# Recurrence of a state-space layer: one decay kept in SBUF, convolution in 64x64 blocks, spreads by chunk

## The chip, the cores and the metric

The kernel runs on one core of a Trainium2 chip. The metric is the time of one execution on the device, in microseconds (us). The engines are TensorE (PE in the profile, its weight loads PEld), VectorE (DVE), ScalarE (ACT), GpSimd (POOL) and the queue of SyncE (SP), which here only issues transfers. SBUF is the memory that all engines work in, PSUM the one that TensorE writes its sums to; GpSimd works in SBUF alone.

## The reference

A decoder layer on 16 sequences of 256 positions and 256 features: a state-space layer, an attention to a second input, and a mixture of 15 experts with a shared one, each added to its input and normalized. Only the first is touched:

```python
x = resid * rsqrt(mean(resid * resid) + EPS) * norm_w
skip = x @ skip_w.T
x = silu(causal_conv(x @ in_w.T, conv_w) + conv_b)       # 512 channels, 4 taps, each channel for itself
A = -exp(A_log)                                          # 512 x 16
delta = softplus(x @ Wd1.T @ Wd2_w.T + Wd2_b)
Bm, Cm = x @ WB.T, x @ WC.T                              # 16 states
# for each position l:
h = exp(delta[l][:, None] * A) * h + (delta[l] * x[l])[:, None] * Bm[l]
y[l] = (h * Cm[l]).sum(-1)
# behind the recurrence:
y = (y + x * W_D) * silu(skip)
out = resid + y @ out_w.T
```

## The kernel before

`mamba_phase` works on one sequence (here: batch b, 0 to 15) at a time. The recurrence over the 256 positions is one instruction of VectorE, `tensor_tensor_scan`, along the free axis. A batch has 512 channels with 16 states each; 128 partitions and 4 blocks of 256 positions (1024 columns) hold 512 of these 8192 pairs, so a batch takes `ITERS` = 16 steps, and the whole phase 256. Step k = 16 b + i belongs to chunk c = i // 4 of the channels (128 channels each) and group nq = i % 4 of the states. The partitions hold 32 channels times 4 states, so delta and delta * x (called dx) are needed in four copies; they are written to DRAM (`dup_rows`) and read back with the copies ("spread"), two chunks (a half, `hf`) at a time.

A step goes through four engines:

- ScalarE, `make_decay(k)` (L617 to L626): 4 activations of 128x256 write exp(a * delta) into the PSUM tile `ps_h[k % 2]`. It waits until step k - 2 is done with that tile.
- GpSimd, `make_injects(p)` (L379 to L402): one multiplication of 128x2048 makes dx * B for steps 2p and 2p + 1, into a ring of 6 steps. The program runs two such pairs ahead. The first of a batch waits for that batch's dx.
- VectorE, `scan(k)` (L791 to L804): h from the decay and the inject; into `h_pool` (SBUF) for the steps that GpSimd weighs, else in place in `ps_h`.
- `weigh(k)`: h * C, by GpSimd for steps 0, 2, 6, 8, 10 and 12 of a batch, by VectorE for the others. TensorE (`sums`) adds the states up, and VectorE multiplies by the skip branch (`gate`).

GpSimd's program in a batch is, in order: injects for steps 4 and 5, `weigh` 0, injects 6/7, `weigh` 2, injects 8/9, injects 10/11, `weigh` 6, injects 12/13, `weigh` 8, injects 14/15, `weigh` 10, injects 0/1 of the next batch, `weigh` 12 and injects 2/3 of the next.

Beside these steps the engines prepare the next batches, by fixed places in their programs: each engine's list below `for k in range(B * ITERS)` says at which step i it does what. ScalarE has, in this order, `make_decay(k + 2)` at each step, the normalization of the batch before (`rows`), the Silu session at step 2 (`silus`, L492 to L510: load of the Silu table, four Silus of the convolution, one of the skip branch, load of the exp and log table), the softplus at steps 5 to 10 (`take_delta` at 8 and 10), and the taking over of projections at steps 9 to 14 and, for the second half of the skip branch, at step 0. TensorE has the convolution (`conv`, four chunks, each four taps with a diagonal 128x128 weight matrix `conv_diag`) at step 15 of the batch ahead (one chunk) and steps 0 and 1. VectorE makes the diagonals once at the start and has `make_dx` for the next batch at steps 9 and 11. The SP queue takes its transfers in program order: for each batch the rows of B and C, save of the first half of delta and of dx, their spreads, then the second half. Only batch 0 spreads its first half by chunk (L303): delta chunk 0, dx chunk 0, delta chunk 1, dx chunk 1.

The waits are semaphore counts written out by hand: `s_decay` and `s_h` count decays and scans, `delta_dup` and `dx_dup` the spreads, `f_conv` pairs of convolution chunks.

Of the kernel before, what the change touches and what calls it, by code (L numbers as in the profile page):

```python
# [11 lines left out]
P = 128  # L12
# [14 lines left out]
JB = P // EB  # L27
ITERS = EC * NQ
# [47 lines left out]
def mamba_phase(nc, dram, X, ident, qk):  # L76
# [3 lines left out]
    with ExitStack() as ctx:  # L80
# [20 lines left out]
        conv_diag = sb("conv_diag", [P, EC, TAPS, P])  # L101
# [44 lines left out]
        ps_a, ps_b = ps("ps_a", [P, 2, L]), ps("ps_b", [P, 2, L])  # L146
        w_v, ctx_v = sb("w_v", [P, DC, D]), sb("ctx_v", [P, DC, L])
# [55 lines left out]

        def inject_count(k):
            return 1 if k == 0 else k // 2 + 2
# [20 lines left out]
        CONV_ORDER = (2, 3, 0, 1)  # L226
# [4 lines left out]
        def _(sp):  # L231
# [70 lines left out]
            def spread_chunk(to, which, c, done):  # L302
                for m in range(MB):  # L303
                    sp.dma_start(to[m * EB:(m + 1) * EB, :, c, :],
                                 dup_dram[0, which, 0].rearrange("(j e) r -> e j r", j=JB)[:, :, c * L:(c + 1) * L]
                                 ).then_inc(done, 16)
# [9 lines left out]
            for b in range(B):  # L316
# [3 lines left out]
                if b == 0:  # L320
                    sp.wait_ge(delta_saved, 16)
                    spread_chunk(delta_n[0], 0, 0, delta_first)
                    sp.wait_ge(dx_saved, 16)
                    spread_chunk(dx_n[0], 1, 0, dx_first)
                    spread_chunk(delta_n[0], 0, 1, delta_dup[0])
                    spread_chunk(dx_n[0], 1, 1, dx_dup[0])
                else:
                    spread_delta(b, 0)
                    spread_dx(b, 0)
# [43 lines left out]
        def _(g):  # L373
# [6 lines left out]
            def make_injects(p):  # L380
# [6 lines left out]
                if p == 0:  # L387
                    g.wait_ge(dx_first, 16 * MB)
                elif i % (ITERS // 2) == 0 or p == NQ // 2:
# [60 lines left out]
        def _(act):  # L450
# [41 lines left out]
            def silus(b):  # L492
# [6 lines left out]
                for n, c in enumerate(CONV_ORDER):  # L499
                    if n % 2 == 0:  # L500
                        act.wait_ge(f_conv, b * 2 + n // 2 + 1)
# [107 lines left out]

            def make_decay(k):  # L610
                if k >= B * ITERS:
                    return
                b, i = divmod(k, ITERS)
                c, nq = divmod(i, NQ)
                if k == 0:
                    act.wait_ge(delta_first, 16 * MB)
                elif i % (ITERS // 2) == 0 or k == NQ:  # L617
# [66 lines left out]
            for k in range(B * ITERS):  # L684
                b, i = divmod(k, ITERS)
                front, entry, tail = b < B - 1, b < B - 2, b > 0
                make_decay(k + 2)
                if tail and i in rows:
# [23 lines left out]
                if front and tail and i == 0:  # L712
                    take_skip(b + 1, 1)
# [2176 lines left out]
```

## Time and profile before

| | us |
|---|---|
| median of the runs | 1805.63 |
| lowest and highest run | 1804.88, 1807.55 |
| profiled execution, its own time | 1806.38 |
| profiled execution, span | 1804.5 |
| granted TensorE clock, mean | 0.957 |

Share of the span in which each engine is busy: TensorE 88%, VectorE 77%, ScalarE 64%, GpSimd 68%. The recurrence lasts from about 48 to 892 us; attention and experts follow. All times of rows are counted from the start of the span. A number in brackets behind an instruction of a timeline is the time that its engine stood idle before it, with what ended it; `x4` says that four instructions of a kind were merged into a row.

### The profile page before, as it was taken

The page shows a single profiled execution, that of the slowest core. Times are in us where ns is not written, and L with a number is a line of the kernel's source. Part 1 is how long each engine was busy: PE and PEld are TensorE (multiplying, and loading weights), DVE is VectorE, ACT ScalarE, POOL GpSimd, SP SyncE. Part 2 cuts the span into 40 slices and gives each one's busy share as a digit, 9 for nine tenths or more (in the row PEclk, how much of TensorE's full clock was granted, in tenths as well). Part 3 has the DMA queues.
Part 4 walks back from the last instruction along what each step waited for, and adds up shares of the span by engine and source line. Part 5 has one row for each costly group of instructions (what it writes and reads, how often), then busy time and mean ns, then how long its engine had stood idle before and what let it go on. Part 6 is the DMA issues. An engine that isn't in the chain of part 4 may idle for free. (4 is left out here: it accounts for less than half of the span.)

```text
span 1804.5 us, 36407 instructions
## 1 busy us (share of the span) xinstructions
PE 1585.0 (88%) x10812; PEld 1146.2 (64%) x10813; DVE 1393.7 (77%) x2238; ACT 1145.9 (64%) x2735; POOL 1225.1 (68%) x894
## 2 busy tenths in 40 slices
PE   8788988888888888885668999998899999999997
PEld 6455554545554555552335666665678999999986
DVE  7899999999999999999956888997533333333388
ACT  4888888888888898887535666665422333333325
POOL 1999999999999999999836788883420344344300
PEclk9999999999999999997868999998999999999999
DMA  8656665545656554556246877553132888888662
GB/s 239 162 116 140 142 153 125 122 116 120 144 138 153 118 119 119 128 135 146 56 125 153 224 205 213 178 162 112 57 132 95 270 277 279 276 276 279 202 263 94
DMA packets 211424, 296.19 MB, mean 164 GB/s; under 512 B 26637, under 2 KB 123283, under 8 KB 209076
## 3 DMA queue, kind: packets, MB, share of 16 engines
q1 hardware_dynamic: 192884, 258.62, 53.4%
q0 software_dynamic: 9888, 27.80, 4.2%
q10 hardware_dynamic: 8512, 8.05, 1.6%
q8 instruction: 70, 1.15, 0.3%
q14 instruction: 70, 0.57, 0.1%
HBM read 225.79 MB, written 70.10 MB: 164 GB/s over the span
## 5 line engine op out<-in xcount | busy, mean ns | idle before, releaser
L801 DVE TENSOR_TENSOR_SCAN ps_h<-ps_h,inject 128x1024 f32<-128x1024 f32 x160 | 365.3, 2283 | 20.4 <-ACT ps_h L625 18.6
L400 POOL TENSOR_TENSOR inject<-common,bc_n 128x2048 f32<-128x2048 f32 x63 | 285.9, 4550 | 44.0 <-issue 44.0
L400 POOL TENSOR_TENSOR inject<-dx_n,bc_n 128x2048 f32<-128x2048 f32 x64 | 290.7, 4557 | 0.0
L625 ACT ACTIVATE ps_h<-common,a_neg 128x256 f32<-128x256 f32 x512 | 212.3, 462 | 78.5 <-DVE hc L814 68.4
L625 ACT ACTIVATE ps_h<-delta_n,a_neg 128x256 f32<-128x256 f32 x512 | 213.0, 461 | 31.7 <-DVE hc L814 23.2
L409 POOL TENSOR_TENSOR h_pool<-h_pool,bc_n 128x1024 f32<-128x1024 f32 x96 | 227.3, 2368 | 0.0
L1605 ACT ACTIVATE expT<-ps_t 128x512 f32<-128x512 f32 x256 | 149.0, 598 | 118.2 <-PE ps_t L2091 110.4
L801 DVE TENSOR_TENSOR_SCAN h_pool<-ps_h,inject 128x1024 f32<-128x1024 f32 x96 | 218.9, 2280 | 5.8 <-PE ps_y L991 2.0
L1762 DVE TENSOR_REDUCE neg_max<-ps_s 128x2 f32<-128x512 f32 x256 | 173.5, 682 | 60.1 <-PE ps_s L2080 58.7
L2733 PE MATMUL ps_uh<-s_xT,arena 128*128 128x128 f32 x1760 | 214.6, 276 | 0.3 <-DVEq L2660 0.3
L2733 PEld LDWEIGHTS ps_uh<-s_xT,arena 128*128 128x128 f32 x1760 | 205.3, 192 | 0.7 <-issue 0.7
L814 DVE TENSOR_TENSOR hc<-ps_h,bc_n 128x1024 f32<-128x1024 f32 x160 | 195.7, 1223 | 5.8
L2445 POOL DMA_INDIRECT token_results<-common,e_y_row x82 | 80.1, 976 | 176.5 <-DVE common L2587 176.5
L2576 DVE SCALAR_TENSOR_TENSOR common<-ps_uh,arena,common 128x128 f32<-128x128 f32 x220 | 67.3, 347 | 161.4 <-PE ps_yy L2742 158.5
L2470 ACT ACTIVATE common<-ps_uh,arena 128x128 f32<-128x128 f32 x220 | 68.7, 363 | 169.7 <-PE ps_uh L2733 169.7
L1562 POOL DMA_INDIRECT slot_rows<-X,slot_of x96 | 94.2, 981 | 46.9 <-issue 24.7
L2742 PE MATMUL ps_yy<-e_down,common 128*128 x440 | 113.4, 380 | 0.0
L991 PE MATMUL ps_y<-h_pool,sel 128*32 128x256 f32 x768 | 61.3, 392 | 51.9 <-POOL h_pool L409 51.9
L991 PE MATMUL ps_y<-hc,sel 128*32 128x256 f32 x1280 | 98.7, 391 | 6.7 <-DVE hc L814 6.7
L2742 PEld LDWEIGHTS ps_yy<-e_down,common 128*128 128x128 f32 x440 | 75.4, 191 | 5.8
L2104 PE MATMUL ps_o<-expT,V 128*32 128x256 f32 x1024 | 73.9, 408 | 0.2 <-ACT expT L1605 0.2
L991 PEld LDWEIGHTS ps_y<-h_pool,sel 128*32 128x32 f32 x768 | 20.9, 110 | 81.2 <-POOL h_pool L409 72.0
(344 smaller groups left out, 3426.6 us busy)
## 6 DMA issues: line engine op xcount, KB each, us to landing
arena<-in_fc1T SPq DMA_DIRECT2D x110, 512.0 KB, 4.2
common<-dup_rows SPq DMA_DIRECT2D x120, 256.0 KB, 5.8
bc_n<-bc_rows SPq DMA_DIRECT2D x64, 256.0 KB, 4.6
delta_n<-dup_rows SPq DMA_DIRECT2D x64, 256.0 KB, 4.4
dx_n<-dup_rows SPq DMA_DIRECT2D x64, 256.0 KB, 7.6
arena<-slot_rows SPq DMA_DIRECT2D x110, 136.0 KB, 3.0
arena<-token_results SPq DMA_DIRECT2D x8, 1536.0 KB, 18.2
dup_rows<-delta SPq DMA_DIRECT2D x32, 256.0 KB, 3.6
```

The lines of the kernel that those rows point to most:

```text
L400: nc.gpsimd.tensor_tensor(inject[:, at:at + 2, :, :], dx_n[c // 2][:, None, :, c % 2, :].to_broadcast([P, 2, JB, L]), bc_n[b % 2][:, 0, nq ...
L409: nc.gpsimd.tensor_tensor(h_pool[:, n % 2, :, :], h_pool[:, n % 2, :, :], bc_n[b % 2][:, 1, i % NQ:i % NQ + 1, :].to_broadcast([P, JB, L]) ...
L625: last = nc.scalar.activation(ps_h[k % 2][:, j, :], delta_n[c // 2][:, j, c % 2, :], ACT.Exp, scale=a_neg[:, c, nq, j:j + 1])
L801: nc.vector.tensor_tensor_scan(out.rearrange("p j t -> p (j t)"), ps_h[k % 2][:, :, :].rearrange("p j t -> p (j t)"), inject[:, k % RING, ...
L814: nc.vector.tensor_tensor(hc[:, n % HCS, :, :], ps_h[k % 2][:, :, :], bc_n[b % 2][:, 1, i % NQ:i % NQ + 1, :].to_broadcast([P, JB, L]), AL ...
L991: last = nc.tensor.matmul(ps_y[c % 2][j * EB:(j + 1) * EB, 0, :], sel[:, :], part[:, j, :], start=False, stop=stop)
L1562: g.indirect_dma_start(out=slots_dram, out_offset=bass.IndirectOffsetOnAxis(ap=slot_of[:, j, t:t + 1], axis=0), in_=X[:, t, :], in_offset= ...
L1605: nc.scalar.activation(expT[:, h % (2 * HG), :, :], ps_t[h % 2][:, :, :], ACT.Exp).then_inc(h_exp, 1)
L1762: nc.vector.tensor_reduce(neg_max[:, b % 2, :, h], ps_s[h % 2][:, :, :], AXX, ALU.max, negate=True).then_inc(h_max, 1)
L2445: g.indirect_dma_start(out=y_dram, out_offset=bass.IndirectOffsetOnAxis(ap=y_row[:, t % ROWS:t % ROWS + 1], axis=0), in_=y[j][:, 0, :], in ...
L2733: last = nc.tensor.matmul(ps_h[j % 2][:, c, :], w1[j % R][:, k, c * P:(c + 1) * P], xT[j % 2][:, k, :], start=(k == 0), stop=(k == DC - 1))
L2742: last = nc.tensor.matmul(ps_y[j % 2], aT[j % 2][:, k, :], w2[:, bass.ds(e, 1), k, :], start=(k == 0), stop=(k == FEC - 1))
```

## The change

- Of step 5 of each batch but the first, the decay is no longer written into `ps_h[1]` but into a new SBUF tile `decay_kept`, by `keep_decay` at step 1, ahead of the Silu session of step 2. The scan of step 5 reads it there. Counts on `s_decay` change for steps 4 and 5.
- The spread of the first half goes by chunk in every batch, with waits on `delta_first` and `dx_first` for chunk 0 and on `delta_dup[0]` and `dx_dup[0]` for chunk 1.
- The rows of `in_w` and of the convolution's weights are reordered on the host, so that `conv` uses 64x64 diagonal blocks: channels of partitions 0 to 63 go to `ps_a` and those of 64 to 127 to `ps_b`. All four chunks are now done at step 0, and the Silus wait for all of them.
- The second half of the skip branch is taken by ScalarE at step 15 of the batch ahead in place of step 0.

```diff
+HP = P // 2
-        conv_diag = sb("conv_diag", [P, EC, TAPS, P])
+        conv_diag = sb("conv_diag", [P, EC, TAPS, HP])
+        decay_kept = sb("decay_kept", [P, JB, L])
...
+        KEPT = 5
+
+        def kept(k):
+            return k >= ITERS and k % ITERS == KEPT
+
+        def decay_count(k):
+            b, i = divmod(k, ITERS)
+            return k + 2 if b > 0 and i == KEPT - 1 else k if kept(k) else k + 1
...
-                if b == 0:
-                    sp.wait_ge(delta_saved, 16)
-                    spread_chunk(delta_n[0], 0, 0, delta_first)
-                    sp.wait_ge(dx_saved, 16)
-                    spread_chunk(dx_n[0], 1, 0, dx_first)
-                    spread_chunk(delta_n[0], 0, 1, delta_dup[0])
-                    spread_chunk(dx_n[0], 1, 1, dx_dup[0])
-                else:
-                    spread_delta(b, 0)
-                    spread_dx(b, 0)
+                if b >= 1:
+                    sp.wait_ge(s_decay, (b - 1) * ITERS + ITERS // 2)
+                sp.wait_ge(delta_saved, 16 * (b * 2 + 1))
+                spread_chunk(b, delta_n[0], 0, 0, delta_first)
+                if b >= 1:
+                    sp.wait_ge(s_inject, inject_count((b - 1) * ITERS + ITERS // 2 - 1))
+                sp.wait_ge(dx_saved, 16 * (b * 2 + 1))
+                spread_chunk(b, dx_n[0], 1, 0, dx_first)
+                spread_chunk(b, delta_n[0], 0, 1, delta_dup[0])
+                spread_chunk(b, dx_n[0], 1, 1, dx_dup[0])
...
-                if p == 0:
-                    g.wait_ge(dx_first, 16 * MB)
-                elif i % (ITERS // 2) == 0 or p == NQ // 2:
+                if i == 0:
+                    g.wait_ge(dx_first, 16 * MB * (b + 1))
+                elif i in (NQ, 2 * NQ):
                     g.wait_ge(dx_dup[c // 2], 16 * MB * (b + 1))
...
-                for n, c in enumerate(CONV_ORDER):
-                    if n % 2 == 0:
-                        act.wait_ge(f_conv, b * 2 + n // 2 + 1)
+                act.wait_ge(f_conv, b * 2 + 2)
+                for c in range(EC):
...
+            def keep_decay(b):
+                c, nq = divmod(KEPT, NQ)
+                act.wait_ge(delta_dup[0], 16 * MB * (b + 1))
+                act.wait_ge(s_h, (b - 1) * ITERS + KEPT + 1)
+                for j in range(JB):
+                    last = nc.scalar.activation(decay_kept[:, j, :], delta_n[c // 2][:, j, c % 2, :], ACT.Exp,
+                                                scale=a_neg[:, c, nq, j:j + 1])
+                last.then_inc(s_decay, 1)
+
             def make_decay(k):
-                if k >= B * ITERS:
+                if k >= B * ITERS or kept(k):
                     return
...
                 make_decay(k + 2)
+                if tail and i == 1:
+                    keep_decay(b)
...
-                if front and tail and i == 0:
-                    take_skip(b + 1, 1)
+                if entry and i == 15:
+                    take_skip(b + 2, 1)
...
-                    nc.vector.tensor_scalar(conv_diag[:, c, k, :], ident[:, :], conv_w[:, c, k:k + 1], None,
-                                            ALU.mult)
+                    for at in (slice(0, HP), slice(HP, P)):
+                        nc.vector.tensor_scalar(conv_diag[at, c, k, :], ident[at, at], conv_w[at, c, k:k + 1], None,
+                                                ALU.mult)
...
             def scan(k):
-                v.wait_ge(s_decay, k + 1)
+                v.wait_ge(s_decay, decay_count(k))
+                decay = decay_kept if kept(k) else ps_h[k % 2]
...
-                    out.rearrange("p j t -> p (j t)"), ps_h[k % 2][:, :, :].rearrange("p j t -> p (j t)"),
+                    out.rearrange("p j t -> p (j t)"), decay[:, :, :].rearrange("p j t -> p (j t)"),
...
-                    pe.wait_ge(f_skip_raw, b * 2 + n // 2 + 1)
+                    pe.wait_ge(f_skip_raw, b * 2 + 2)
                 for k in range(TAPS):
-                    last = nc.tensor.matmul((ps_b if c // 2 else ps_a)[:, c % 2, :], conv_diag[:, c, k, :],
-                                            xin[:, c, k:k + L], start=(k == 0), stop=(k == TAPS - 1))
-                if n % 2:
-                    last.then_inc(f_conv, 1)
+                    for c in range(2):
+                        to = slice(c * HP, (c + 1) * HP)
+                        for at, dst in ((slice(0, HP), ps_a), (slice(HP, P), ps_b)):
+                            last = nc.tensor.matmul(dst[to, n, :], conv_diag[at, n * 2 + c, k, :],
+                                                    xin[at, n * 2 + c, k:k + L], start=(k == 0),
+                                                    stop=(k == TAPS - 1))
+                last.then_inc(f_conv, 1)
...
-                if front and i in (0, 1):
-                    conv(b + 1, i + 1)
-                if front and i == 1:
-                    conv(b + 1, 3)
+                if front and i == 0:
+                    conv(b + 1, 0)
+                    conv(b + 1, 1)
...
+    def by_halves(a):
+
+        return a.reshape(2, 2, 2, HP, -1).transpose(1, 2, 0, 3, 4).reshape(EI, -1)
...
-        "in_wT": i["L0_attn_in_w"].T, "skip_wT": i["L0_attn_skip_w"].T,
-        "conv_w": col(i["L0_attn_conv_w"][:, 0, :]), "conv_b": col(i["L0_attn_conv_b"]),
+        "in_wT": by_halves(i["L0_attn_in_w"]).T, "skip_wT": i["L0_attn_skip_w"].T,
+        "conv_w": col(by_halves(i["L0_attn_conv_w"][:, 0, :])), "conv_b": col(i["L0_attn_conv_b"]),
```

## Rows read from the trace of the kernel before

**Rows 1.** Waits of VectorE, 100 to 820 us: us in total, times, longest.

```profile
DVE ps_h L801 <- ACT ps_h L625: 16.9, 13, 1.3
...
DVE ps_h L801 <- POOL inject L400: 1.3, 1, 1.3
```

**Rows 2.** Timeline of VectorE: start, us, line, instruction, idle time before it.

```profile
81.92 0.69 DVE L788 TENSOR_TENSOR dx<-ps_a,u 128x512 f32<-128x512 f32 x1 [0.15 <-ACT delta L546]
...
102.67 2.28 DVE L801 TENSOR_TENSOR_SCAN h_pool<-ps_h,inject 128x1024 f32<-128x1024 f32 x1
...
119.19 2.30 DVE L801 TENSOR_TENSOR_SCAN ps_h<-ps_h,inject 128x1024 f32<-128x1024 f32 x1 [1.30 <-ACT ps_h L625]
...
135.06 0.68 DVE L788 TENSOR_TENSOR dx<-ps_a,common 128x512 f32<-128x512 f32 x1
...
171.57 2.30 DVE L801 TENSOR_TENSOR_SCAN ps_h<-ps_h,inject 128x1024 f32<-128x1024 f32 x1 [1.30 <-ACT ps_h L625]
...
187.45 0.68 DVE L788 TENSOR_TENSOR dx<-ps_a,u 128x512 f32<-128x512 f32 x1
...
194.51 0.69 DVE L788 TENSOR_TENSOR dx<-ps_b,u 128x512 f32<-128x512 f32 x1 [0.41 <-ACT delta L546]
...
842.84 2.28 DVE L801 TENSOR_TENSOR_SCAN h_pool<-ps_h,inject 128x1024 f32<-128x1024 f32 x1
```

**Rows 3.** Timeline of GpSimd, batches 0 to 3.

```profile
45.35 4.67 POOL L396 TENSOR_TENSOR inject<-common,bc_n 128x1024 f32<-128x1024 f32 x2 [9.66 <-DMA common<-dup_rows]
...
90.68 2.41 POOL L409 TENSOR_TENSOR h_pool<-h_pool,bc_n 128x1024 f32<-128x1024 f32 x1
...
148.65 4.54 POOL L400 TENSOR_TENSOR inject<-common,bc_n 128x2048 f32<-128x2048 f32 x1 [2.89 <-issue]
...
171.28 2.39 POOL L409 TENSOR_TENSOR h_pool<-h_pool,bc_n 128x1024 f32<-128x1024 f32 x1
...
173.58 9.07 POOL L400 TENSOR_TENSOR inject<-dx_n,bc_n 128x2048 f32<-128x2048 f32 x2
...
201.47 4.54 POOL L400 TENSOR_TENSOR inject<-common,bc_n 128x2048 f32<-128x2048 f32 x1 [2.89 <-issue]
```

**Rows 4.** Waits of GpSimd, 100 to 820 us.

```profile
POOL inject L400 <- issue: 41.4, 14, 3.8
```

**Rows 5.** Timeline of the SP queue, batches 0 and 1 (x: issues).

```profile
38.59 7.46 SPq L304 DMA_DIRECT2D common<-dup_rows  x16
...
137.03 1.76 SPq L299 DMA_DIRECT2D common<-dup_rows  x4
```

**Rows 6.** Timeline of ScalarE about the Silu session of batch 1.

```profile
164.75 1.28 ACT L494 ACT_TABLE_LOAD   x1
...
169.87 3.27 ACT L625 ACTIVATE ps_h<-common,a_neg 128x256 f32<-128x256 f32 x8
```

**Rows 7.** Duration min/median/max in ns of one VectorE and one GpSimd line.

```profile
L1776 DVE TENSOR_TENSOR rope_a<-rope_a,rope_b x14: 675/678/1178, 920.9 to 1201.3; 128x512 f32<-128x512 f32 x14
...
L1525 POOL TENSOR_TENSOR krope_b<-ctxT,common x28: 713/724/1173, 915.0 to 1198.6; 128x256 f32<-128x256 f32 x28
```

**Rows 8.** Timeline of VectorE, the one long case of that line.

```profile
957.27 1.18 DVE L1776 TENSOR_TENSOR rope_a<-rope_a,rope_b 128x512 f32<-128x512 f32 x1
```

**Rows 9.** Timeline of GpSimd, the same moment.

```profile
956.64 1.26 POOL L1523 TENSOR_TENSOR krope_a<-ctxT,common 128x512 f32<-128x512 f32 x1
...
957.86 1.87 POOL L1525 TENSOR_TENSOR krope_b<-ctxT,common 128x256 f32<-128x256 f32 x2
```

**Rows 10.** Timeline of TensorE, convolution and column blocks, batch 1.

```profile
159.07 2.00 PE L928 MATMUL ps_b<-xin,conv_diag 128*128 128x256 f32 x8
...
169.22 0.61 PE L991 MATMUL ps_y<-hc,sel 128*32 128x256 f32 x8
```

**Rows 11.** Timeline of GpSimd and TensorE, start-up.

```profile
34.44 1.26 POOL L425 TENSOR_TENSOR hc<-hc,h_pool 128x512 f32<-128x512 f32 x1
...
35.67 3.62 PE L1040 MATMUL ps_h<-hc,delta_n 128*128 128x256 f32 x16
```

More of the change, by code:

```diff
@@ L224, in mamba_phase @@
         block = ctx.enter_context(nc.Block())
-        CONV_ORDER = (2, 3, 0, 1)
         FIRST, NEXT, REST = slice(0, TT), slice(TT, NT // 4), slice(NT // 4, NT)
@@ L300, in spread_delta, with spread_chunk @@
                                  dup_dram[b, 0, hf].rearrange("(j e) r -> e j r", j=JB)).then_inc(delta_dup[hf], 16)
-            def spread_chunk(to, which, c, done):
+            def spread_chunk(b, to, which, c, done):
                 for m in range(MB):
                     sp.dma_start(to[m * EB:(m + 1) * EB, :, c, :],
-                                 dup_dram[0, which, 0].rearrange("(j e) r -> e j r", j=JB)[:, :, c * L:(c + 1) * L]
+                                 dup_dram[b, which, 0].rearrange("(j e) r -> e j r", j=JB)[:, :, c * L:(c + 1) * L]
                                  ).then_inc(done, 16)
@@ L614, in make_decay @@
                 c, nq = divmod(i, NQ)
-                if k == 0:
-                    act.wait_ge(delta_first, 16 * MB)
-                elif i % (ITERS // 2) == 0 or k == NQ:
+                if i == 0:
+                    act.wait_ge(delta_first, 16 * MB * (b + 1))
+                elif i in (NQ, 2 * NQ):
                     act.wait_ge(delta_dup[c // 2], 16 * MB * (b + 1))
@@ L921, in conv @@
             def conv(b, n):
-                c = CONV_ORDER[n]
                 if b == 0:
@@ L1072, in _ @@
             pe.wait_ge(pads_set, 3)
-            for n in range(EC):
+            for n in range(2):
                 conv(0, n)
@@ L1088, in _ @@
                 project_skip(1, hf)
-            conv(1, 0)
             for k in range(B * ITERS):
@@ L1116, in _ @@
                     project_skip(b + 2, 0)
-                if entry and i == 15:
-                    conv(b + 2, 0)
                 if b == B - 1 and i in (8, 9):
```

## The prediction

> **What bounds the kernel now.** I read the page first, for the shares of the engines, then the waits of VectorE and GpSimd over the recurrence, then the timelines of these two engines for one batch, laid beside each other. By the page's shares (the table above) no engine is at its limit over the whole span, but the recurrence, the first half of it, is another matter. There VectorE works without a gap but for one stall in each of the batches 1 to 14: 13 waits of at most 1.3 us for ScalarE's decay (16.9 us), and a fourteenth of 1.3 for which an inject of GpSimd is named, which came last by the profile [rows 1]. It stands in front of the scan of step 5 [rows 2]. One batch, from one `make_dx(.., 0)` to the next, takes 187.45 - 135.06 = 52.39 us, of which 1.30 is this stall: VectorE has 51.09 us of its own work. Over all batches the mean is (842.84 - 102.67) / 14 = 52.87 us [rows 2]; the surplus of 0.48 comes from a delta that is late in every second batch (one such wait of 0.41 is shown) and costs 0.8 us there, with the short wait behind it.
>
> GpSimd is nearly as full. From one batch's first inject to the next are 201.47 - 148.65 = 52.82 us, of which it idles 2.89 [rows 3]: 49.93 us of work. The idle time is always ahead of the first inject of a batch, 14 times and 41.4 us in all [rows 4]. It waits there for the first half of dx, whose spread is issued from 137.03 on behind that of delta [rows 5] and is in at 148.65, which is 13.59 us after `make_dx` began at 135.06. So both engines have a stall of their own, VectorE at step 5 and GpSimd at step 0, and each has about 50 us of work in a batch.
>
> **What the change does to each stall.** *The decay of step 5.* ScalarE's Silu session stands between the decays of steps 4 and 5: from the table load at 164.75 to the decays at 169.87 [rows 6]. The change makes decay 5 ahead of it, with four activations of the same size, so ScalarE's work stays the same. Decay 4, done before by 164.75, comes later by these four at most (half of the 3.27 at 169.87, some 1.65): by 166.4, and its scan starts one scan and one weighing, some 3.5 us, before step 5's could at 170.27, so at about 166.8. Decay 6 is made where decay 5 stood, by 171.9 with the session 1.65 later too and one decay fewer behind it; its scan comes at 173.7 at the earliest. The stall of 1.30 goes: 14 x 1.30 = 18.2 us, if nothing takes its place.
>
> *The spreads by chunk.* The first 1 MB (chunk 0 of delta and of dx) is now all that the first inject needs. Batch 0 has this order already: first issue at 38.59 [rows 5], first inject at 45.35 [rows 3], 6.76 us. From 137.03 that gives 143.79, which is 8.73 us after `make_dx` where it was 13.59. The eight further issues keep SP until about 144.5; behind them stand the saves of the second half, whose spread waits for the batch's last decay anyway: nothing. GpSimd's stall goes wherever it is not done with its earlier work sooner than that.
>
> *The collision.* The scan of step 5 now reads its decay from SBUF, and its second input, `inject`, is in SBUF as before. No scan before had two inputs in SBUF: the decay lay in PSUM. What happens to such an instruction beside a busy GpSimd is shown later in the trace. `rope_a<-rope_a,rope_b` takes 678 ns at the median of 14, but 1178 once [rows 7]. That once, it started at 957.27 while GpSimd's `krope_a` ran from 956.64 to 957.90 [rows 8, 9]; it ended 0.55 after that one's end, so it had waited for it. GpSimd's next two instructions took 1.87 instead of 2 x 0.724, so they in turn waited 0.42 to 0.46 [rows 7, 9]. The two exclude each other for whole instructions, and the one that waits gets its turn at the next boundary. For the scan (2.28 us) the block on GpSimd is between 1.9 and 2.3 us; I take 2.1. The Trainium skill says the same of this pair (SBUF — State Buffer, "Who interferes with whom": VectorE's second SBUF input comes through a read interface shared with GpSimd, and the later one blocks), and it would speak against this step by the same wait; the trace agrees, 1178 against 678 ns.
>
> So VectorE's wait at step 5 depends on where GpSimd's queue stands when the scan comes. Let D be the start of the batch's first inject, from the start of `make_dx` before it. The scan comes at 171.57 - 1.30 - 135.06 = 35.21 [rows 2]. GpSimd's boundaries behind the first inject are, from 148.65 [rows 3]: D + 22.63 (`weigh` of step 2 begins), D + 24.93 (the inject for steps 8 and 9 begins) and D + 29.43 (that inject ends, 4.50 of the pair that starts at 173.58). With D = 8.73 the scan falls into that last inject, which runs from 33.66 to 38.16, and waits 2.95. With some 0.05 for the handing over I take 3.0.
>
> Does the queue reach D = 8.73? GpSimd needs 49.93 + 2.1 = 52.0 us a batch; VectorE now needs 51.09 + 3.0 = 54.1. So GpSimd arrives 2 us early and waits for dx again: the state keeps itself. A late second delta only shortens the wait (to 2.2), since the scan then comes later into the same inject. The state is entered in batch 1: in batch 0 GpSimd is free 90.68 + 2.41 - 81.92 = 11.2 after `make_dx` [rows 2, 3], and the start-up (below) brings it to about 10.7. The scan of batch 1 comes at 119.19 - 1.30 - 81.92 = 35.97 [rows 2], just behind the boundary at 10.7 + 24.93 = 35.6; the inject then costs 10.7 + 29.43 - 35.97 = 4.2.
>
> *The convolution in 64x64 blocks.* Of each diagonal block only two of its four 64x64 quarters hold anything; 16 matmuls become 32 small ones, and 32 instructions (two for each matmul) become 64. Before: 2.00 us for 8 instructions, 8.0 us in all [rows 10]. The trace has small blocks in one direction only, 128x32: 8 in 0.61 us, against 2.00 for 8 full ones. At that pace 64 take 4.9 us; with two at a time, 8.0; with none beside another, 16. I take the nearest row, 4.9, and 8.0 would be hidden as well: they can start at 159.1, and the session's first Silu doesn't come before 164.75 + 1.67 + 1.28 = 167.7. The Trainium skill lets the four 64x64 tiles work independently (TensorEngine Tiling (Array Packing), "Tiling Modes"); no row before shows it for blocks of 64 rows, and the sum would be the same by it.
>
> *The skip half* moves from step 0 to step 15 on ScalarE, 0.6 us that was and stays inside its idle time. If that cover were gone, decay 2 would come 0.6 later, with 0.8 to spare.
>
> *The start-up.* Here the convolutions lie on the path, so some 3 us are to be had, but project_k follows and its second half waits for GpSimd's rope, until 34.44 + 1.26 = 35.70; the 16 matmuls at 35.67 show that half at 37.5 before [rows 11]. So 1.8 us remain for VectorE. The 32 smaller diagonals in place of 16 are made ahead of that and don't count. GpSimd's first inject, behind the first half of dx and not behind the rope, gains between 1.8 and 3; I take 2.3.
>
> **The sum.** Batch 1: 4.2 - 1.3 = +2.9. Batches 2 to 14: seven with a wait of 3.0 in place of 1.3, +11.9; six that follow a late delta, 2.2 for 1.3, +5.4. Batch 15, which had no stall: +2.2. Start-up: -1.8. Together +20.6, on the profiled execution's 1806.4 us: 1827.0, or 1826 against the median of 1805.6, which lies 0.75 lower.
>
> **Rivals.**
> (a) GpSimd stays late. If its queue stands at D = 11 in every batch, the scan comes just ahead of the boundary at D + 24.93 and waits 0.8; then 52.0 us of GpSimd's own set the batch, and D returns to 11 by itself. That is 14 x (52.0 - 52.87) = -12.2, +0.8 in batch 15, -1.8 at the start: 1793, faster. For it: D in batch 1 is only 0.3 from it. Against it: a late delta (0.8) uses up the whole margin, seven times, and one miss leads into the forecast's state for good. It decides from D = 11.0 in batch 1 on. A run that stays here for some batches and falls then lies between 1793 and 1826.
> (b) The scan doesn't collide, as no scan before did. Then the 18.2 are gained in full, with 1.8 at the start: 1786. For it: a scan uses 2.28 us for 1024 columns and reads each input less densely than the instruction that was seen to collide. Against it: whole instructions excluded each other [rows 7 to 9].
> (c) The chunks bring dx no earlier, so that this part of the change does nothing. D stays at 13.6, the scan falls into the inject that ends at D + 22.63 and waits 1.1: the batch takes 52.2, -9.4 +1.1 -1.8: 1796. Against it: batch 0.
> (d) The blocks don't overlap. The convolutions end 16 after 159.1, the session comes 7.4 late, and the scan of step 6 waits for its decay some 4.6: +3.3 in 14 batches, 1852.
>
> **Chances.** Forecast 0.55; (a) throughout 0.12, for part of the batches 0.13; (b) 0.11; (c) 0.05; (d) 0.04. Of the mixed ones I count 0.05 as faster and 0.07 as slower, and 0.03 of the forecast, with an early dx, as no change. Faster by over 0.2%: 0.33; within 0.2% (3.6 us, about what a measurement of this kernel can tell from no change): 0.04; slower: 0.63. The forecast's own range comes from dx: D between 8.1 and 9.3 gives a wait of 2.4 to 3.6, 1818 to 1834. The whole range takes in (a), (c) and the mixed ones: 1790 to 1834.
>
> **What would show it.** The scan `ps_h<-decay_kept,inject`: some 5 us long on the average by the forecast, 3 by (a), 2.3 by (b). GpSimd: one instruction near it longer by 2.1, and the idle time ahead of the first inject still there, near 2 us. First inject 8.7 after `make_dx`. Batches of 54.1. ScalarE no longer named ahead of step 5's scan. The convolution's 64 instructions within 5 us. I am wrong if that scan takes 2.3 us everywhere, or if it waits less than 1 us in most batches.

## The result, and the profile after

The changed kernel takes 1836.24 us (median of 4 runs, 1834.17 to 1843.65) against 1806.59 for the kernel before (4 runs beside it): a ratio of 1.017, 95% interval 1.0148 to 1.0192. It is slower by some 30 us. The forecast was 1826, with a range that ended at 1834. The profiled execution took 1834.17 us, the lowest of the four and 27.8 more than that of before; the working below is made against it. Its mean granted TensorE clock is lower than before (0.932 against 0.957), but that isn't what costs: the fastest version below has 0.943.

The two kinds of scan of VectorE, 35 to 900 us, by shape: sum and mean (ns) of busy time, then the idle time before them.

```profile
L823 DVE TENSOR_TENSOR_SCAN ps_h<-ps_h,inject 128x1024 f32<-128x1024 f32 x140 | 319.4, 2281 | 2.4 <-ACT ps_h L643 1.7
L823 DVE TENSOR_TENSOR_SCAN ps_h<-decay_kept,inject 128x1024 f32<-128x1024 f32 x15 | 82.3, 5488 | 0.0
```

The scan that reads its decay from SBUF takes 5.49 us on the average, the others 2.28. The wait for GpSimd is inside the instruction's own time, so no idle time shows it and VectorE looks busier than before (1450.8 us against 1393.7). The stalls of [rows 1] are gone, and GpSimd now has two waits in a batch instead of one. The waits of both engines, 100 to 840 us: sum, times, longest.

```profile
POOL inject L410 <- DVE ps_h L823: 31.3, 14, 2.2
...
POOL inject L410 <- DMA common<-dup_rows: 25.2, 11, 3.1
...
DVE dx L809 <- ACT delta L555: 1.1, 6, 0.2
```

One batch in full, as in [rows 2, 3]. VectorE's timeline, then GpSimd's.

```profile
469.07 0.69 DVE L809 TENSOR_TENSOR dx<-ps_a,common 128x512 f32<-128x512 f32 x1
...
503.16 1.22 DVE L836 TENSOR_TENSOR hc<-ps_h,bc_n 128x1024 f32<-128x1024 f32 x1
504.30 5.32 DVE L823 TENSOR_TENSOR_SCAN ps_h<-decay_kept,inject 128x1024 f32<-128x1024 f32 x1
509.65 1.22 DVE L836 TENSOR_TENSOR hc<-ps_h,bc_n 128x1024 f32<-128x1024 f32 x1
...
523.47 0.69 DVE L809 TENSOR_TENSOR dx<-ps_a,u 128x512 f32<-128x512 f32 x1 [0.19 <-ACT delta L555]
```

```profile
478.01 4.54 POOL L410 TENSOR_TENSOR inject<-common,bc_n 128x2048 f32<-128x2048 f32 x1 [2.09 <-DMA common<-dup_rows]
...
500.59 2.38 POOL L419 TENSOR_TENSOR h_pool<-h_pool,bc_n 128x1024 f32<-128x1024 f32 x1
502.91 4.55 POOL L410 TENSOR_TENSOR inject<-dx_n,bc_n 128x2048 f32<-128x2048 f32 x1
509.70 4.52 POOL L410 TENSOR_TENSOR inject<-dx_n,bc_n 128x2048 f32<-128x2048 f32 x1 [2.24 <-DVE ps_h L823]
```

Read them together. GpSimd's first inject starts 478.01 - 469.07 = 8.94 us after `make_dx`. The scan of step 5 begins at 504.30, 35.23 after it, inside the inject for steps 8 and 9, which ends at 502.91 + 4.55 = 507.46. The scan ends 2.16 later, at 509.62: it stood for 3.16 us and then ran. GpSimd's next inject needs a place in the ring that this scan frees, so GpSimd idles 2.24; that is how the block on GpSimd shows itself here, not as a longer instruction. The batch takes 523.47 - 469.07 = 54.40.

Where the 27.8 us lie (starts of the scans of step 0, of the last scan and the end of the last gating, before and after): first scan +0.3 (47.84, 48.12); batch 0 +6.1 (54.83, 60.96); batches 1 to 14 +21.2 (740.17, 761.38); batch 15 up to its last scan +3.6 (46.74, 50.29); from there to the last gating -2.5; behind the recurrence -0.8.

### The profile page after: what moved, and what is told of

Its sections match the earlier page's. It is cut to its first block and busy times, and to the rows that moved or that the text cites. A ratio compares the mean times of both kernels' runs of the same rounds, so it can differ in the third digit from the quotient of the medians.

```text
span 1832.4 us, 37612 instructions
## 1 busy us (share of the span) xinstructions
PE 1550.8 (85%) x11324; PEld 1099.0 (60%) x11325; DVE 1450.8 (79%) x2254; ACT 1143.5 (62%) x2735; POOL 1225.9 (67%) x894
## 3 DMA queue, kind: packets, MB, share of 16 engines
q1 hardware_dynamic: 210164, 258.63, 52.7%
## 5 line engine op out<-in xcount | busy, mean ns | idle before, releaser
L823 DVE TENSOR_TENSOR_SCAN ps_h<-ps_h,inject 128x1024 f32<-128x1024 f32 x145 | 330.8, 2281 | 2.4 <-ACT ps_h L643 1.7
L643 ACT ACTIVATE ps_h<-common,a_neg 128x256 f32<-128x256 f32 x452 | 188.1, 462 | 115.3 <-DVE hc L836 106.2
L1015 PE MATMUL ps_y<-hc,sel 128*32 128x256 f32 x1280 | 103.7, 398 | 28.4 <-DVE hc L836 28.4
L952 PE MATMUL ps_a<-xin,conv_diag 64*64 64x256 f32 x512 | 79.1, 474 | 35.6 <-ACT skip_raw L499 35.6
L978 PE MATMUL ps_a<-zabs,half_ident 128*128 128x512 f32 x32 | 30.9, 1068 | 71.5 <-ACT zln L546 71.5
L952 PEld LDWEIGHTS ps_a<-xin,conv_diag 64*64 64x64 f32 x512 | 46.3, 168 | 66.4 <-ACT skip_raw L499 42.7
L1015 PEld LDWEIGHTS ps_y<-hc,sel 128*32 128x32 f32 x1280 | 34.0, 111 | 83.3 <-DVE hc L836 47.6
```

The lines of the kernel that those rows point to most:

```text
L643: last = nc.scalar.activation(ps_h[k % 2][:, j, :], delta_n[c // 2][:, j, c % 2, :], ACT.Exp, scale=a_neg[:, c, nq, j:j + 1])
L823: nc.vector.tensor_tensor_scan(out.rearrange("p j t -> p (j t)"), decay[:, :, :].rearrange("p j t -> p (j t)"), inject[:, k % RING, :, :]. ...
L952: last = nc.tensor.matmul(dst[to, n, :], conv_diag[at, n * 2 + c, k, :], xin[at, n * 2 + c, k:k + L], start=(k == 0), stop=(k == TAPS - 1))
L1015: last = nc.tensor.matmul(ps_y[c % 2][j * EB:(j + 1) * EB, 0, :], sel[:, :], part[:, j, :], start=False, stop=stop)
```

## The experiments

Ratios are to the kernel before, run beside each version on the same chip; its medians there were 1806.28 us (decay 5 in PSUM again, whole halves, 2 us later, bq moved), 1806.83 (the two with a gap) and 1804.40 (the others).

**Decay 5 in PSUM again.**

```
         def kept(k):
-            return k >= ITERS and k % ITERS == KEPT
+            return False
...
-                if tail and i == 1:
-                    keep_decay(b)
```

> The kernel after, but the decay of step 5 is made in PSUM behind the Silu session again, as before; blocks, chunked spreads and the skip half stay. Theory (the scan with two SBUF inputs is what costs the batches): the stall of about 1.3 us at step 5 comes back, batches go from 54.5 to 52.3 to 52.9 us, GpSimd's first inject stays 9 us after make_dx. The 8.1 us scaling of bq in batch 0 and the later start stay, since they don't come from the decay: 14 x (52.6 - 54.4) = -25, -3 at the last batch: about 1808 us. Rival (the blocks, the chunks or the skip half cost the batches): batches stay above 54 and the time at about 1836.

Measured: 1810.62 us, 1.0027 (1.0012 to 1.0041). The stall at step 5 is back; the wait of VectorE for ScalarE, 100 to 840 us:

```profile
DVE ps_h L821 <- ACT ps_h L643: 19.1, 14, 1.4
```

Batches 2 to 14 take 52.93 (before 52.91, after 54.59), and the last gating ends at 897.38 us against 925.48 after and 896.84 before. So the kept decay costs 28 us between the traced executions, and 26 between the medians. The blocks, the chunks and the skip half change the end of the recurrence by less than 1 us on balance (the first scan comes 2.3 later than before, and the last gating 2.0 sooner behind the last scan). The median lies 4.3 us above before all the same, and 6.8 above the traced execution, which was the fastest of ten; where these lie is not shown, as the others were not traced. One part of the expectation failed: the scaling of bq (a 128x2 tile of the attention, which VectorE scales once, behind the last step of batch 0) took 0.83 us here, not 8. It depends on where GpSimd stands when it comes, as the scan does. The kept decay alone, on the kernel before, was not tried: its 4 KB in each partition are those that the 64x64 diagonals set free.

**The other input in PSUM.** The scan of step 5 reads a PSUM tile instead of `decay_kept`, so that this version leaves out the recurrence of step 5; everything else of the change stays.

```
-                    out..., decay[:, :, :].rearrange("p j t -> p (j t)"),
+                    out..., ps_h[k % 2][:, :, :].rearrange("p j t -> p (j t)"),
-                    inject[...], 0.0, ALU.mult, ALU.add)
+                    inject[...], 0.0, ALU.min if kept(k) else ALU.mult, ALU.add)
```

> The kernel after; only the scan of step 5 in batches 1 to 15 reads another first input: the state of step 3 that lies in PSUM, with min for mult so that its values stay small. ScalarE still makes the decay ahead of the Silu session, into SBUF, at the same place; nobody reads it (the recurrence of step 5 is thereby another one). Theory (the wait comes from the second SBUF input beside GpSimd, and from nothing else in the change): this scan takes 2.28 us like the others, the stall at step 5 is gone, batches of 51.1 to 52, last batch -4: 1836 - 14 x 3 - 4 = 1790 us, less than before by 0.9%. Rival (ScalarE's new order or the chunked spreads make the scan of step 5 or 6 late): a wait for ScalarE of over 1 us per batch shows up and the time stays over 1805.

Measured: 1786.48 us, 0.9899 (0.9877 to 0.9922). All scans take 2.28, and VectorE waits for nothing from batch 2 on:

```profile
L822 DVE TENSOR_TENSOR_SCAN ps_h<-ps_h,inject 128x1024 f32<-128x1024 f32 x160 | 365.1, 2282 | 2.5 <-ACT ps_h L643 1.7
```

Batches 2 to 14 take 51.19, the 51.09 of own work that the prediction read from [rows 2]. Without this collision the change would be worth 1%, and with it the same kernel is 50 us slower. That the time is the 1786 of rival (b) is partly luck: the scaling of bq in batch 0, met below, still costs 6.1 here, which (b) didn't count, and late deltas that are gone and a shorter tail give it back. ScalarE's new order and the spreads make nothing late. It also tells that the place of one input decides, not the scan as such.

**The phase: whole halves.** Batches 1 to 15 spread whole halves again, as before.

```
-                spread_chunk(b, delta_n[0], 0, 0, delta_first)
...
+                else:
+                    spread_delta(b, 0)
+                    spread_dx(b, 0)
```

> The kernel after, with the spreads of batches 1 to 15 by whole halves again, as before. Theory (the phase of GpSimd's queue against the scan sets the wait): the first inject is back at 13.5 to 14 us after make_dx, the scan of step 5 comes about 1.1 us ahead of a boundary of GpSimd (D + 22.6 against 35.2) and takes about 3.4 us in place of 5.5; batches of 52.2; the scaling of bq is back near 1 us, since GpSimd waits for dx then. 1836 - 14 x 2.2 + little = 1798 to 1803 us. Rival 1 (a scan with two inputs in SBUF takes about 5.5 us by itself): it stays at 5.5 and the time at about 1836. Rival 2 (it waits for whatever stands in GpSimd's queue, two instructions deep): over 5.5 us, slower than 1836.

Measured: 1824.00 us, 1.0133 (1.0061 to 1.0205; four runs from 1820.95 to 1846.65), 21 to 26 over what was expected. The scan takes 4.00 us on the average. Two things were missed. The first inject comes 13.8 to 15.4 us after `make_dx`, not 13.6, so the wait is longer. And the GpSimd instruction that now stands behind the scan is the weighing of step 2, for which TensorE waits. The timelines of GpSimd, TensorE, ScalarE and VectorE in one batch:

```profile
278.83 4.35 POOL L419 TENSOR_TENSOR h_pool<-h_pool,bc_n 128x1024 f32<-128x1024 f32 x1
...
283.24 1.08 PE L1015 MATMUL ps_y<-h_pool,sel 128*32 128x256 f32 x8 [4.36 <-POOL h_pool L419]
284.25 2.08 PE L968 MATMUL ps_a<-db,w_d 97*128 97x256 f32 x4
...
286.36 0.60 ACT L533 ACTIVATE zabs<-ps_a 128x512 f32<-128x512 f32 x1 [2.35 <-PE ps_a L968]
...
292.52 2.30 DVE L823 TENSOR_TENSOR_SCAN ps_h<-ps_h,inject 128x1024 f32<-128x1024 f32 x1 [1.01 <-ACT ps_h L643]
```

The weighing takes 4.35 instead of 2.35, the sums and the projection behind it start late, ScalarE's softplus waits 2.35 for that, and the decays queued behind it come 1.01 late for VectorE. So a block of 2 us on GpSimd comes back as a second stall of 1 us. Batches 2 to 14 take 54.45. In batch 13 the scan took longest (GpSimd's timeline, then the scan):

```profile
760.72 4.59 POOL L410 TENSOR_TENSOR inject<-common,bc_n 128x2048 f32<-128x2048 f32 x1
765.23 2.38 POOL L419 TENSOR_TENSOR h_pool<-h_pool,bc_n 128x1024 f32<-128x1024 f32 x1
767.53 4.57 POOL L410 TENSOR_TENSOR inject<-dx_n,bc_n 128x2048 f32<-128x2048 f32 x1
...
763.89 10.36 DVE L823 TENSOR_TENSOR_SCAN ps_h<-decay_kept,inject 128x1024 f32<-128x1024 f32 x1
```

It did not get its turn at 765.31, where an instruction of GpSimd ended, nor at the next end, but only when GpSimd was held by the ring.

**The phase: 2 us later.** The first chunk of dx behind both chunks of delta.

```
+                if b >= 1:
+                    spread_chunk(b, delta_n[0], 0, 1, delta_dup[0])
                 spread_chunk(b, dx_n[0], 1, 0, dx_first)
```

> The kernel after, with one change of order: in batches 1 to 15 the second chunk of delta is spread ahead of the first chunk of dx, which comes four issues later. Theory: the first inject moves from 9.0 to about 11.1 us after make_dx, the boundary D + 24.93 lies at 36.0, just behind the scan's arrival at 35.2, so the scan waits 0.8 and takes about 3.1 us; batches of 52 to 52.3; 1836 - 14 x 2.2 - 2 = about 1802 us, with the scaling of bq as slow as it is now. Rival (the wait doesn't go by the phase): the scan stays at 5.5 and the time at 1836; if the inject comes at only 10 us, the scan waits 4.2 and takes 6.5, and the time is about 1850.

Measured: 1817.88 us, 1.0066 (1.0043 to 1.0089), with runs from 1807.57 to 1825.95; 1802 was expected. In the profiled execution (1810.50) the scan comes during the weighing of step 2 from batch 2 on, waits for its end and takes 3.0 to 4.4 us; batches 2 to 14 take 52.56. This bears out that the phase sets the wait, though not the time that was worked out from it. Why the median lies 7 us above this execution stays open: the others were not traced.

**The phase: 1.5 us sooner.** The first chunk of dx ahead of that of delta.

```
+                if b >= 1:
+                    sp.wait_ge(dx_saved, 16 * (b * 2 + 1))
+                    spread_chunk(b, dx_n[0], 1, 0, dx_first)
                 spread_chunk(b, delta_n[0], 0, 0, delta_first)
```

> The kernel after, with one change of order: in batches 1 to 15 the first chunk of dx is spread ahead of the first chunk of delta. Theory: GpSimd's first inject comes 1.2 to 1.6 us sooner, 7.5 us after make_dx in place of 9.0; the inject in which the scan of step 5 falls ends sooner by as much, so the wait goes from 3.2 to about 1.8 and the batch from 54.5 to 53.1: 1836 - 14 x 1.4 - 1 = about 1816 us. The idle time of GpSimd ahead of the first inject falls from 2.2 to about 1. Rival (the wait is not set by the end of that inject): 1836.

Measured: 1819.12 us, 1.0075 (1.0052 to 1.0099). One batch: `make_dx`, the first inject, the scan of step 5.

```profile
514.76 0.69 DVE L811 TENSOR_TENSOR dx<-ps_a,u 128x512 f32<-128x512 f32 x1 [0.79 <-ACT delta L557]
...
521.91 4.52 POOL L412 TENSOR_TENSOR inject<-common,bc_n 128x2048 f32<-128x2048 f32 x1 [1.06 <-DMA common<-dup_rows]
...
549.99 4.14 DVE L825 TENSOR_TENSOR_SCAN ps_h<-decay_kept,inject 128x1024 f32<-128x1024 f32 x1
```

The first inject comes 7.15 after `make_dx`, 1.8 sooner than after; the scan arrives at 35.23 as ever and takes 4.14 instead of 5.3 to 6.6. Batches 2 to 14: 53.47. So the wait goes with the boundaries of GpSimd, sooner and later, while the scan and its arrival stay as they are.

**The scaling of bq moved.** Ahead of the recurrence instead of between its steps.

```
             make_dx(0, 1)
+            v.wait_ge(qk.got, 16 * K_LOADS)
+            nc.vector.tensor_scalar(qk.bq[:, :], qk.bq[:, :], SCALE, None, ALU.mult).then_inc(diag_made, 1)
...
-                if b == 0 and i == 15:
```

> The kernel after, with the scaling of bq done by VectorE ahead of the recurrence instead of between its steps in batch 0. Theory: batch 0 loses the 7 us that this instruction waited for two injects of GpSimd; but batch 1 then starts as early as was forecast and its scan of step 5 waits some 4 us instead of 0.7; net -3 to -6 us: about 1831 us. Rival (the 6 us of batch 0 come from the chunked spread itself, and the scaling only shows them): batch 0 stays at 60 to 61 us and the time at 1836.

Measured: 1834.71 us, 1.0154 (1.0136 to 1.0172): 1.5 less than after, which is within the uncertainty, where 3 to 6 was expected. Batch 0 gives back what it had lost and more (52.7 against 60.96), but the scan of step 5 in batch 1 then takes 8.95 us instead of 3.00, since it lost its turn at the first boundary (GpSimd's weighing ended 2.31 after its arrival and the next inject went ahead of it). Here bq itself, with no GpSimd instruction running, took 0.16 us.

```profile
45.48 0.16 DVE L882 TENSOR_SCALAR bq<-bq 128x2 f32<-128x2 f32 x1
...
116.75 8.95 DVE L823 TENSOR_TENSOR_SCAN ps_h<-decay_kept,inject 128x1024 f32<-128x1024 f32 x1
```

**The diagonals in two passes.** First all on partitions 0 to 63, then all on 64 to 127.

```
-            for c in range(EC):
-                for k in range(TAPS):
-                    for at in (slice(0, HP), slice(HP, P)):
+            for at in (slice(0, HP), slice(HP, P)):
+                for c in range(EC):
+                    for k in range(TAPS):
```

> The kernel after, with the 32 diagonals of 64x64 made in two passes, first all on partitions 0 to 63, then all on 64 to 127, in place of by turns. Theory (the turn between the halves of the partitions is what makes each take 0.265 us): the diagonals take 6 to 6.5 us in place of 8.4, the first dx comes 1 to 2 us sooner, and the time falls by 1 to 2 us: about 1834.5. Rival (a 64x64 instruction takes 0.26 wherever it starts): no change, 1836.

Measured: 1835.36 us, 1.0162 (1.0140 to 1.0184), within its uncertainty the time after. The diagonals did get faster. The timelines of VectorE and the SP queue, first after, by turns, then with two passes (31 of the 32 lie in the stretch shown):

```profile
8.79 2.10 DVE L776 TENSOR_SCALAR conv_diag<-ident,conv_w 64x64 f32<-64x64 f32 x8
...
38.28 0.34 SPq L302 DMA_DIRECT2D dup_rows<-dx  x1
38.67 1.41 SPq L314 DMA_DIRECT2D common<-dup_rows  x3
```

```profile
8.84 5.32 DVE L776 TENSOR_SCALAR conv_diag<-ident,conv_w 64x64 f32<-64x64 f32 x31
...
33.77 0.34 SPq L297 DMA_DIRECT2D dup_rows<-delta  x1
...
35.73 0.34 SPq L302 DMA_DIRECT2D dup_rows<-dx  x1
38.45 1.76 SPq L314 DMA_DIRECT2D common<-dup_rows  x4
```

That is 0.26 us each by turns and 0.17 in passes. The Trainium skill names a cause (VectorE: DVE Perf Modes, "Two Vector instructions with no wait between them": an instruction is held until the earlier ones have finished when its start quadrant changes); the trace agrees with it by these two numbers. The first dx was saved 2.5 us sooner (35.73 against 38.28), and still the first spread was issued at 38.45, 0.2 sooner than after and where it was before ([rows 5]: 38.59).

**Without the kept decay, with both mends.** The first of these experiments with bq early and the diagonals in passes.

> The kernel after with the decay of step 5 in PSUM again behind the Silu session, with the scaling of bq ahead of the recurrence, and the diagonals in two passes. Theory: batches as before (52.9), the start sooner by some 2 us than with the decay alone put back: 1805 to 1809 us, within 0.2% of before. Rival (the scaling of bq or the diagonals still cost more): 1811 or over.

Measured: 1802.61 us, 0.9984 (0.9972 to 0.9995): level with before, or 0.2% below it.

**A gap left for the scan.** Both mends, and in batches 1 to 15 the inject for steps 8 and 9 in two instructions of one step each, the second behind the scan of step 5. The second kernel also spreads dx first.

```
+                if b > 0 and i == KEPT + 3:
+                    for n in range(2):
+                        if n:
+                            g.wait_ge(s_h, b * ITERS + KEPT + 1)
+                        nc.gpsimd.tensor_tensor(inject[:, at + n, :, :], ...).then_inc(s_inject, 1)
+                    return
```

> The kernel after, with the scaling of bq ahead of the recurrence, the diagonals in two passes, and in batches 1 to 15 the inject for steps 8 and 9 split: GpSimd makes step 8's, waits for the scan of step 5, and then makes step 9's. Theory: with the first inject 9 us after make_dx, the half for step 8 ends at 9 + 24.9 + 2.3 = 36.2, 1.0 after the scan's arrival at 35.2; GpSimd leaves the gap to VectorE, and nothing is queued ahead of the scan. The scan takes 3.2 us, VectorE needs 51.1 + 1.0 and GpSimd 49.9 + 2.3 a batch: batches of 52.1 to 52.4, against 52.9 before: 1796 us, faster than before by 0.5%. Rival (the scan waits for both halves, or GpSimd with its longer hold becomes the bound): batches of 53 or over and 1807 or over.

Measured: 1800.46 us, 0.9962 (0.9948 to 0.9977), where 1796 was expected. The scan takes 3.82 on the average: 3.15 to 4.26 from batch 3 on but 6.00 and 4.56 in batches 1 and 2, where it lost a turn.

> The same as the other kernel of this call, and the first chunk of dx spread ahead of the first of delta. Theory: the half for step 8 ends at 7.2 + 24.9 + 2.3 = 34.4, ahead of the scan, which waits for nothing (2.28 us); but GpSimd then idles some 3 us for the scan and becomes the bound: 49.9 + 2.3 to 3.1 a batch, 52.2 to 53.0. 1795 to 1805 us. Rival (GpSimd's idle time ahead of the first inject takes this up and VectorE's 51.2 us set the batch): 1785.

Measured: 1798.42 us, 0.9953 (0.9940 to 0.9966), the lowest median of the versions that leave the computation whole, though its interval overlaps that of the version above. GpSimd and VectorE in one batch:

```profile
481.19 2.35 POOL L430 TENSOR_TENSOR h_pool<-h_pool,bc_n 128x1024 f32<-128x1024 f32 x1
483.50 2.37 POOL L417 TENSOR_TENSOR inject<-dx_n,bc_n 128x1024 f32<-128x1024 f32 x1
488.11 2.36 POOL L417 TENSOR_TENSOR inject<-dx_n,bc_n 128x1024 f32<-128x1024 f32 x1 [2.24 <-DVE ps_h L835]
...
484.36 3.67 DVE L835 TENSOR_TENSOR_SCAN ps_h<-decay_kept,inject 128x1024 f32<-128x1024 f32 x1
```

The half for step 8 ends at 485.87, the scan has waited 1.51 and runs, and GpSimd idles 2.24. GpSimd no longer waits for dx in this execution; its 49.93 + 2.24 = 52.2 us of work and hold are near what the batch takes (52.27 on the average, 52.91 before). So the gap costs GpSimd nearly what VectorE gains: of the 1% that the other input in PSUM shows, half is had.

## Why the prediction was wrong, point by point

Against the profiled executions +20.6 us was forecast and +27.8 measured. Batch 0 is +6.1 of the difference, the waits of batches 2 to 14 +4.6, the start-up +2.1 and batch 15 +1.4; batch 1 takes back 3.5 and the tail, from the last scan on, 3.3. So the forecast came as near as it did because errors of both signs met.

**The mechanism of the scan was right, its size was not.** The long scan, the first inject near 8.7, the batches near 54.1 and the idle time of GpSimd near 2 were all forecast. A scan with both inputs in SBUF excludes GpSimd's instructions (5.49 against 2.28 us), as [rows 7 to 9] suggested; with one input in PSUM it doesn't. The 51.19 us of a batch without the collision and the mean wait of 3.34 give 54.53 of the 54.59 measured. Rival (b) fell by that, (c) by the first inject at 8.9 instead of 13.6, (d) by the convolution, and (a), the late GpSimd, was not entered. That (a) wasn't isn't to the forecast's credit: the first inject of batch 1 came at 12.2, not 10.7, and so beyond the 11.0 from which (a) was to decide. VectorE was held by bq there, and with bq early (12.3) the scan lost its turn, which neither (a) nor the forecast counted. Rival (c) was priced too low: the phase it assumed costs 1824, not 1796, by a longer wait, the second stall that the blocked weighing makes, and the one scan of 10.36.

**The waits of batches 2 to 14** were mis-sized. 3.0 was forecast for seven and 2.2 for six, 2.63 on the average; their mean is 3.34. The first inject comes at 8.9 to 10.1 rather than 8.73, and the late delta of every second batch, which was to shorten the wait, all but disappears (six waits, none over 0.2), since VectorE is later itself. Together 52.91 + 17.3 / 13 = 54.24 a batch was forecast and 54.59 measured: 4.6 us of the miss.

**Batch 0** is the term that was missing: +6.1 where nothing was counted. VectorE's small scaling of bq between two batches meets two injects back to back. VectorE, then GpSimd:

```profile
101.05 8.11 DVE L898 TENSOR_SCALAR bq<-bq 128x2 f32<-128x2 f32 x1
109.08 2.28 DVE L823 TENSOR_TENSOR_SCAN h_pool<-ps_h,inject 128x1024 f32<-128x1024 f32 x1
...
97.80 2.37 POOL L419 TENSOR_TENSOR h_pool<-h_pool,bc_n 128x1024 f32<-128x1024 f32 x1
100.12 9.02 POOL L410 TENSOR_TENSOR inject<-common,bc_n 128x2048 f32<-128x2048 f32 x2
```

It waited for both and ended with the second, at 109.14. The same in the kernel before:

```profile
102.00 0.75 DVE L876 TENSOR_SCALAR bq<-bq 128x2 f32<-128x2 f32 x1
...
100.37 2.35 POOL L409 TENSOR_TENSOR h_pool<-h_pool,bc_n 128x1024 f32<-128x1024 f32 x1
```

There it had collided too, but at the end of a weighing (102.72), and cost next to nothing; the scan followed at 102.67 [rows 2]. The chunked spread moved GpSimd's queue under it: with whole halves again the scaling took 1.58. It has one tensor as input, not two. The Trainium skill counts a `tensor_scalar` between SBUF tiles among the instructions that can take the shared pair of ports (SBUF — State Buffer, "Who interferes with whom"); the trace agrees: 8.11 us here and 2.08 in the first version with a gap, both beside an inject, 0.16 without. The prediction followed the instructions that the change edits, and this one, which it doesn't edit, is in no term of its sum.

**Batch 1** was forecast at +2.9 and came out at -0.6 (52.37 before, 51.72 after), by luck. VectorE was 8 us later in it, so its scan met the end of an inject and took 3.00. The two errors belong together: with bq early, batch 0 takes 52.7 and the scan of batch 1 8.95.

**Batch 15** cost 3.6 up to the last scan instead of 2.2: its scan took 6.30. The tail was not in the sum at all: the last gating comes 2.5 us sooner behind the last scan, and the work behind the recurrence takes 0.8 less. Why is not shown.

**The start-up** was forecast to gain 1.8 and lost 0.3. Two steps failed. The diagonals were held to be ahead of the path; 32 by turns take 8.4 us where 16 of the full size had taken 3.5, the first dx came at 37.57 instead of 36.50, and the first spread left right behind its save. And the limit was put down to project_k and the rope, whereas the first scan waits for an inject and that for the first spread; with the diagonals mended, the saves of delta and dx were issued 2.7 and 1.5 us sooner than before, but the first spread still left at 38.45, so that the slower diagonals cost 0.2 there at most. It then waits for the save of delta, issued at 33.77 (36.49 before), right behind the four spreads of the rows of B and C (31.10; 31.39 before). That save took 4.7 us to land, against 2.1 before, so it landed when it did before. That these four spreads hold it back is read from the times alone; a kernel with another order wasn't tried.

**The turn at the next boundary** was too simple a rule. In the 15 batches after, the scan always had it, because the ring held GpSimd at that very boundary. Where GpSimd's next instruction was ready, over the profiled executions of all these kernels, the scan had its turn at 29 boundaries and was passed over at 8; bq was passed over each time it met two injects back to back (5 kernels of 5). What decides is not shown: with whole halves, 14 scans that came 0.4 to 1.8 us ahead of the end of an inject had their turn at it, and the one of batch 13, 1.42 ahead, did not.

**The blocks and the skip half** cost VectorE nothing, as forecast: its waits for ScalarE's decays are gone. The convolution's 64 instructions, forecast at 4.9 us, take 3.7 in batch 1 and 5.4 in the batch shown above. These are the windows of that one, then of batch 1: busy us of the engines, and the granted clock after POOL's column.

```profile
492.50:493.20 0.70, 0.70 (x12) 0.51 (x16) 0.70 (x1) 0.70 (x3) 0.70 (x1) 0.97 1.03 225
493.20:496.20 3.00, 3.00 (x32) 1.87 (x28) 2.91 (x3) 2.03 (x7) 3.00 (x3) 0.50 1.05 260
496.60:497.90 1.30, 1.30 (x25) 0.71 (x17) 1.30 (x3) 1.30 (x5) 1.30 (x1) 1.00 0.02 9
53.60:57.30 3.70, 3.69 (x68) 2.43 (x72) 2.58 (x2) 3.11 (x8) 3.70 (x2) 1.00 1.05 216
```

At the full clock (2.4 GHz) four blocks start every 0.21 us, at 0.50 (1.2 GHz) every 0.43. TensorE had idled 2.56 us ahead of these blocks, and the clock fell 0.7 us into them. Either way it ends ahead of the Silus, the first of which starts at 501.17 in the batch shown.

## What to carry to other kernels

An instruction of VectorE that GpSimd's instructions hold up is priced by where GpSimd's queue stands when it arrives: lay the two timelines over each other, and do so for every such instruction near the change, small ones and unedited ones too, since a spread that comes earlier moves the whole queue. A stall of one engine that is turned into such a wait gains only as far as this wait is shorter than the stall was; if the instruction can't have an input in PSUM, put the hold into GpSimd's own program (a shorter instruction, then a wait), and count that hold in GpSimd's batch. Where a blocked instruction has consumers on other engines, follow them one round further.

## What the runs showed of the hardware

- A scan of 128x1024 with both inputs in SBUF waits for the running GpSimd instruction: 2.16 us behind its end, 2.4 to 10.4 us in all; with one input in PSUM 2.28 on the average of 160 cases in one kernel, none over 2.30.
- A waiting instruction of VectorE isn't sure of its turn when GpSimd's instruction ends: 8 of 37 times the next one of GpSimd, already ready, went first. Each such loss costs 2.3 to 4.5 us, as long as that instruction takes, and 6.9 where two follow.
- A `tensor_scalar` of 128x2, SBUF to SBUF, takes 0.16 us alone and up to 8.11 beside GpSimd.
- `tensor_scalar` instructions of 64x64 start 0.17 us apart on the same half of the partitions and 0.26 apart when the half changes each time.
- Four matmul instructions of 64x64 in the four quarters of the array run side by side: the 64 of a convolution take 3.7 us at the full clock, where 8 of the 32 full ones took 2.00 [rows 10].
